# Down projections of the experts in two banks of PSUM instead of one

## What was changed

The down projections get a bank each from a list: bank 1 for numbers 0 to 4 and for the even ones, bank 2 for 5, 7, 9, 11, 13 and 15. Each waits for the additions up to the last one that read the same bank. Bank 2 held scores of the causal attention before, so its users also wait for the last copy out of it.

```diff
@@ -1328,7 +1328,8 @@
 
 
         SCORE_BANKS = [[1], [4], [5, 6], [2, 3]]
-        UP_BANKS, DOWN_BANK, OUT_BANKS = [0, 4], 1, [1, 7]
+        DOWN_BANKS = [1 if i % 2 == 0 or i < 5 else 2 for i in range(OWN * NE)]
+        UP_BANKS, OUT_BANKS = [0, 4], [1, 7]
         NQ = OWN * NE
         halves = [0]
         for u in range(OWN * NKV):
@@ -1566,9 +1567,11 @@
                     pe.wait_ge(d_gelu, i + 1)
                     pe.wait_ge(ld_pj, 16 * NE)
                     pe.wait_ge(d_lg, 1)
-                    pe.wait_ge(d_acc, i)
+                    pe.wait_ge(d_acc, max([k + 1 for k in range(i) if DOWN_BANKS[k] == DOWN_BANKS[i]], default=0))
+                    if DOWN_BANKS[i] == 2:
+                        pe.wait_ge(c_pT[0], OWN * NKV)
                     for f in range(FCH):
-                        done = mm(bank[DOWN_BANK][:, 0:D], hid[i % 2][:, f * P:(f + 1) * P],
+                        done = mm(bank[DOWN_BANKS[i]][:, 0:D], hid[i % 2][:, f * P:(f + 1) * P],
                                   pj[e][:, f, :], start=(f == 0), stop=(f == FCH - 1))
                     done.then_inc(d_dn, 1)
 
@@ -1740,7 +1743,7 @@
                     dv.wait_ge(d_dn, i + 1)
                     dv.wait_ge(d_gate, o + 1)
                     dv.wait_ge(d_acc, i)
-                    vec.scalar_tensor_tensor(xo[:, o, :], bank[DOWN_BANK][:, 0:D], wsel[:, o, e:e + 1],
+                    vec.scalar_tensor_tensor(xo[:, o, :], bank[DOWN_BANKS[i]][:, 0:D], wsel[:, o, e:e + 1],
                                              xo[:, o, :], ALU.mult, ALU.add).then_inc(d_acc, 1)
                 elif kind == "zs":
                     dv.wait_ge(d_acc, NE * (i + 1))
```

## What the kernel has to compute

```python
def _L1_ffn_ref(x, gate_w, fc_w, proj_w):     # E = 8, K = 2, D = 128
    xt = x.reshape(-1, d)
    gates = jax.nn.softmax(xt @ gate_w, axis=-1)
    top_v, top_i = jax.lax.top_k(gates, K)
    top_v = top_v / jnp.sum(top_v, axis=-1, keepdims=True)
    h = jnp.einsum('nd,edf->enf', xt, fc_w)          # 128 -> 512
    h = jax.nn.gelu(h, approximate=False)
    eo = jnp.einsum('enf,efd->end', h, proj_w)       # 512 -> 128
    ...
    out = jnp.sum(sel * top_v[:, :, None], axis=1)
x = _layernorm(x + _L1_ffn_ref(x, ...), axis=-1)
```

## The kernel as it stood

| what | value |
|---|---|
| median time (3 runs) | 480.46 us |
| time of the profiled execution | 480.48 us |
| span of its slowest core, core 4 | 478.7 us |
| spans of the 8 cores | 475.7 to 478.7 us |
| PE busy | 446.4 us (93%) |
| DVE busy | 383.6 us (80%) |
| ACT busy | 373.0 us (78%) |
| PE busy from 424 to 451 us | 25.99 of 27.00 us |
| PE busy from 451 to 461 us | 10.00 of 10.00 us |
| PE busy from 461 to 476 us | 11.74 of 15.00 us |

### Profiler output for the unedited kernel

One profiled execution on the slowest core, in us unless ns is written; L12 is line 12 of the kernel. 1 busy time (PEld: TensorE's weight loads), 2 busy tenths in 40 slices (PEclk: granted clock), 3 DMA queues, 4 the chain that ended last, 5 costly groups with the idle time before them and its releaser, 6 DMA issues.

```text
span 478.7 us, 10943 instructions; the slowest of 8 cores (475.7 to 478.7 us)
## 1 busy us (share of the span) xinstructions
PE 446.4 (93%) x4108; PEld 278.9 (58%) x4108; DVE 383.6 (80%) x752; ACT 373.0 (78%) x841; POOL 198.3 (41%) x240
## 2 busy tenths in 40 slices
PE   5999999999999999998779999999998888999995
PEld 2443434343434444444447777777777777777995
DVE  5799988989898979429988899999999976786442
ACT  3559998989898979854757999999999997357451
POOL 8400000011111111218878888888888844221000
PEclk9999999999999999999999999999999999999999
DMA  5133334740000000002100110414442000000000
GB/s 155 22 50 51 49 46 110 228 132 6 2 2 1 0 2 1 2 18 49 24 22 23 24 24 13 138 33 132 131 117 64 12 1 0 2 1 2 1 7 7
DMA packets 19029, 20.41 MB, mean 43 GB/s; under 512 B 5204, under 2 KB 14208, under 8 KB 18592
## 3 DMA queue, kind: packets, MB, share of 16 engines
q1 hardware_dynamic: 18544, 19.51, 16.6%
q10 hardware_dynamic: 432, 0.20, 0.2%
HBM read 12.88 MB, written 0.13 MB: 27 GB/s over the span
## 4 chain that ended last, share of the span: by engine, by line
PE 49%; POOL 28%; issue 10%; DVE 8%; ACT 3%; DMA 1%; POOLq 0%; SPq 0%; DVEq 0%
PE psum L328 15%; PE psum L294 13%; POOL b_ss L1232 9%; POOL b_r L1220 7%; POOL b_p L1212 5%; DVE a_mx L531 4%; POOL b_r L1247 3%; PE psum L311 2%; PE psum L378 2%; PE psum L401 2%; PE psum L1560 2%; POOL stat L1207 2%; PE psum L1571 2%; PE psum L352 1%; PE psum L1525 1%
## 5 line engine op out<-in xcount | busy, mean ns | idle before, releaser
L531 DVE TENSOR_REDUCE a_mx<-psum 128x1 f32<-128x1024 f32 x128 | 155.6, 1224 | 19.3 <-PE psum L328 19.1
L437 ACT ACTIVATE a_p<-psum 128x512 f32<-128x512 f32 x256 | 137.6, 598 | 20.4 <-PE psum L311 9.9
L311 PE MATMUL psum<-a_q,a_k 64*128 64x512 f32 x256 | 97.2, 451 | 0.0
L328 PE MATMUL psum<-a_k,a_q 64*128 64x512 f32 x256 | 93.0, 444 | 0.8 <-DVE a_mx L531 0.8
L294 PE MATMUL psum<-a_p,a_v 128*18 128x256 f32 x1024 | 79.8, 385 | 0.2 <-ACT a_oT L475 0.2
L328 PEld LDWEIGHTS psum<-a_k,a_q 64*128 64x128 f32 x256 | 37.7, 184 | 54.8 <-issue 28.3
L583 POOL CAST a_nmax<-a_mx 128x8 fp32r<-128x8 f32 x16 | 3.2, 198 | 155.3 <-DVE a_mx L531 155.3
L974 ACT ACTIVATE b_p<-b_p,b_mx,b_ss 128x128 f32<-128x128 f32 x128 | 61.7, 484 | 3.4 <-POOL b_mx L1240 3.2
L1232 POOL TENSOR_TENSOR b_ss<-b_ss,minus_half 128x16 f32<-128x16 f32 x16 | 46.7, 2918 | 1.8 <-DVE b_ss L1065 1.1
L311 PEld LDWEIGHTS psum<-a_q,a_k 64*128 64x128 f32 x256 | 38.8, 184 | 7.7 <-ACT a_p L437 6.4
L1212 POOL TENSOR_TENSOR b_p<-b_p,b_rd 128x512 f32<-128x512 f32 x32 | 33.2, 1040 | 22.8 <-DVE b_rd L1118 22.8
(11 more groups left out here) (226 smaller groups left out, 943.6 us busy)
## 6 DMA issues: line engine op xcount, KB each, us to landing
b_va<-b_v SPq DMA_DIRECT2D x30, 128.0 KB, 2.3
b_rot<-in_c_rot SPq DMA_DIRECT2D x2, 1024.0 KB, 10.5
b_kT<-in_fc_w SPq DMA_DIRECT2D x8, 256.0 KB, 3.7
b_wqkv<-in_wqkv SPq DMA_DIRECT2D x2, 768.0 KB
b_rot<-in_c_rope SPq DMA_DIRECT2D x1, 1024.0 KB, 6.4
a_k<-a_hi SPq DMA_DIRECT2D x28, 32.0 KB
a_q<-a_hi SPq DMA_DIRECT2D x28, 32.0 KB
b_wqkv<-in_proj_w SPq DMA_DIRECT2D x3, 256.0 KB, 4.3
```

The lines of the kernel that those rows point to most:

```text
L311: mm(out, krows[g][rows, kt * P:(kt + 1) * P], qrows[g][rows, q0:q0 + BANK], start=True, stop=True).then_inc(a_soon, 1)
L328: done = mm(out[i], qrows[g][rows, q0:q0 + P], krows[g][rows, i * BANK:(i + 1) * BANK], start=True, stop=True)
L437: act.activation(probs[t % PROBS][:, :], out, ACTF.Exp, scale=1.0 / float(DH0) ** 0.5).then_inc(a_act, 1)
L531: vec.reduce_max(mx[u % 2][:, qt, hh:hh + 1], psum[:, 2 * (k % 2):2 * (k % 2) + 2, :].rearrange("p a k -> p (a k)"), AXX).then_inc(a_dve, 1)
```

## Expected

TensorE was taken to set the end. Breaks of 0.61, 0.70 and 0.77 us sum to 2.08; less 0.07 and some 0.03 for the Gelu, about 2.0 us come off 480.46: 478.5 us, range 477.7 to 479.8.

## On the chip

The edit hardly moved the run time (-0.22%).

| | before | after |
|---|---|---|
| median time | 480.77 us (23 runs) | 479.66 us (23 runs) |
| time of the profiled execution | 480.48 us | 479.97 us |
| its span, slowest core | 478.7 us (core 4) | 476.4 us (core 6) |
| spans of the 8 cores | 475.7 to 478.7 us | 474.5 to 476.4 us |
| addition 9 to addition 15 (start to start) | 10.29 us | 8.28 us |

The ratio is 0.9978, with a 95% interval of 0.9972 to 0.9984: the kernel became 1.1 us faster (0.8 to 1.3 us), where 2.0 us were forecast.

What follows compares the result with a forecast made beforehand.

Steps and rivals of the forecast that it cites:

- the tail: End of the kernel, where TensorE runs expert projections almost without a break; forecast to lose about 2.0 us.
- three breaks of TensorE: Waits of TensorE ahead of projections 10, 14 and 15 for the addition: 0.61, 0.70 and 0.77 us, sum 2.08 us.
- the Gelu: With two hid buffers, projection 15 waits for Gelu 15, giving back 0.07 us; Gelu 11 ahead of up projection 13, some 0.03.
- the path that ends last: TensorE's expert projections, then only an addition, a normalization and the store; all of the about 2.0 us was claimed there.
- The other side: Earlier engines, their work the same, might meet a little differently and lose 2.5 us, giving 481.0 us.

## Afterwards

### Why the prediction was right in the tail and wrong in the sum

The prediction read three breaks of TensorE out of the timeline, where a down projection waits for the addition that empties the one bank: 0.61, 0.70 and 0.77 us. It took 0.1 us off for the Gelu, which would become the next thing waited for, held that some 2.0 us stay on the path that ends last, and subtracted them from the time: 478.5 us. The time became 479.66 us in the median against 480.77 us: 1.1 us less.

**The breaks were sized rightly.** The stretch from the addition of projection 9 to that of projection 15 went from 10.29 to 8.28 us on all eight cores, 2.01 us less. Apart, too: with bank 2 for projections 13 and 15 alone the stretch took 8.87 us (1.42 less, and 1.40 were worked out), with bank 2 for projection 9 alone 9.70 us (0.59 less, and 0.58 were worked out).

**The Gelu gave back about what was said.** Additions 14 and 15 stand 1.01 us apart instead of 0.89, and that 0.12 us is projection 15 waiting for Gelu 15. Of the 2.08 us of breaks 2.01 us came out. The alternating banks give no more than this, because `hid` has two buffers as well.

**The tail does lie on the path that ends last.** When down projections 11 to 15 were also cut to a quarter of their sum, which leaves out a part of the result, the tail became 4.69 us shorter than before, and the time 4.9 us. With the last two breaks alone removed, 1.42 us less in the tail gave 1.4 us less in the time.

**The step that failed is the last one: that all of the 2.0 us come off the time.** The prediction subtracted them from 480.46 us and put nothing for what lies between the end of the cores' spans and the end of the time. A span ends with the last instruction that the profile counts on a core. The time of the kernel before stands 1.80 us above its slowest core's span, within 0.05 us in each of 52 executions. The time of the changed kernel stands 2.71 us above it (1.99 to 3.57 in 21 executions), and 2.53 us in another set of 11. So of 2.0 us won in the tail, 0.7 to 0.9 us were lost behind the spans.

**The cause is a late fetch of the last 16,384 bytes of TensorE's instructions.** Before, that packet started 3 to 6 us ahead of the end of the span; in the changed kernel it started 1.2 to 2.3 us behind the end on six cores, and on two none was recorded. With 32 instructions that wait for nothing put behind the last down projection, where TensorE is idle, the fetch started 3.3 to 4.1 us ahead of the end again and the time stood 1.82 us above the span. That kernel took 478.36 us, 0.9955 of the time before (0.9943 to 0.9968): 2.2 us less by the medians, 2.0 us by the means. The unpadded kernel in the same rounds had 0.9982. The padding also brings TensorE to the end of its program later, 1.4 us ahead of the end of the span instead of 4.1 us. But the same padding on the kernel before does that too, and there the time did not change (1.0003, 0.9994 to 1.0012). Four other kernels fit. The fetch was ahead of the end in the kernel before loaded again and in the one with bank 2 for projections 13 and 15 alone; the one with the shortened sums had none in its last 17 us. They stood 1.77 to 1.81 us above the span. With bank 2 for projection 9 alone the fetch started 1.1 to 1.8 us behind the end on all eight cores, and the time stood 2.39 us above the span.

The trace of the kernel before has 33 such packets against some 8,410 recorded instructions of TensorE. The Trainium skill, "Runtime: NRT & Kernel Launch", section "Instruction fetch mechanics", says that an engine's instructions are refilled in blocks of 16 KiB, 256 instructions each. The trace agrees: 8,410 / 33 = 255. The same section of the Trainium skill says that the cost of crossing such a boundary is "mostly hidden". The trace agrees for a fetch inside the kernel, around which TensorE was busy 10.00 of 10.00 us (451 to 461 us); the late one at the end went with 0.6 to 0.9 us.

**The other side** was put at 481.0 us, if the engines ahead of the tail met otherwise. From the first up projection to addition 9 it is 31.75 us in both kernels, within 0.01 us on every core, and the starts of that projection lie between 429.6 and 432.6 us over the cores of the two. No loss shows there; it lies behind the end, which the prediction had not considered.

**What stays open.** That TensorE needs this block for what it still has to do after the kernel, and that the time ends later for it, is argued from fetch and time moving together; no record names the instruction that waits. What starts the fetch late is not settled either. The changed kernel has one instruction fewer on TensorE than before. But the kernel with bank 2 for projection 9 alone has as many as before and at the same places; only projection 9 has lost its wait for an addition, and projection 10 waits for an earlier one. Its last four additions stand 1.79, 1.66 and 1.67 us apart, as before, and still its fetch was late on all eight cores. And the changed kernel, run unaltered a second time, fetched 6.5 us ahead of the end on one core and behind it on four. So neither the length of the program nor the breaks at its end decide it alone.

### What to carry to other kernels

Taking out a wait was worth what the timeline shows between two groups, less what the next buffer in the ring allows: in three kernels that sum held within 0.04 us of the measured stretch. Before such a sum is taken off the time, compare time and span in both versions. Where their difference moves, something sits behind the last instruction, and a fetch of instructions in the last microseconds is the first thing to look for in the DMA records. A few instructions without work, placed where the engine is idle at the end, can then be worth nearly as much as the change itself: here 1.0 us, of which 0.7 us lay behind the spans, beside 1.1 us.

### What the runs showed of the hardware

- The time exceeds the slowest span by 1.75 to 1.85 us in 52 executions of the kernel before, on two chips, and by 1.98 to 3.57 us in 32 executions of the changed one: a scatter sixteen times as wide, which goes with one late fetch of 16,384 bytes of TensorE's instructions.
- Two programs with the same number of TensorE instructions at the same places, which differ in the waits of two down projections, fetched the last block 2.5 to 6.1 us ahead of the end and 1.1 to 1.8 us behind it.
- The kernel before, loaded again, differed from itself by 0.4 us (0.9990, 0.9981 to 0.9999), all of it in the spans, which is as much as some of the effects studied here.
- Down projection 14 went into one bank of PSUM while VectorE read the other; the additions around it stand 0.89 us apart, the time of eight matmuls, and take 0.35 us as before, so neither shows a disturbance by the other.
